# Experts over token rows grouped by expert, in 18 blocks of 384 rows, in place of every expert over every token

## The chip, the cores and the metric

The kernel runs on one core of a Trainium2 chip. The metric is the device time of one launch in microseconds (us), the median of several runs. A profile is one execution recorded by the hardware profiler; its span goes from the first instruction to the last.

In the views PE is TensorE's matmul and PEld its weight load, DVE is VectorE, ACT is ScalarE, POOL is GpSimd, SP is the engine that issues most of the DMAs; SPq is SP's issuing of DMAs.

## What is computed

Four batches of 512 tokens with 128 features go through a cross-attention layer (L0), a causal self-attention and a second cross-attention (all with 16 heads of 8, a residual and a layer norm), then a mixture of experts with residual and layer norm. The part that matters here:

```python
def _moe(x, rw, rb, w1, b1, w2, b2):          # E = 8 experts, D = 128, FF = 512, K = 2
    xf = x.reshape(T, D)                      # 2048 tokens
    router_weights = softmax(xf @ rw + rb)
    topw, topi = top_k(router_weights, K)
    topw = softmax(topw)
    combine = zeros((T, E)).at[arange(T)[:, None], topi].add(topw)
    h = gelu(einsum('td,edf->etf', xf, w1) + b1[:, None, :], approximate=False)
    eo = einsum('etf,efd->etd', h, w2) + b2[:, None, :]
    return einsum('etd,te->td', eo, combine)
x = layernorm(x + moe(x))
```

The reference runs all eight experts over all tokens and gives weight zero to the six that a token did not choose.

## The kernel before

The kernel has two parts, `attention` (lines 102 to 955) and `experts` (from line 964). Each engine has its own instruction stream; streams meet only in semaphores, and a `Block` ends with a barrier of all engines.

**Attention.** A unit is one layer of one batch; there are 12 (`UNITS`), the last four being the second cross-attention. Time is cut into slots of 16 heads. In slot k every engine works on the scores of unit k (for the row maxima), on the scores and exponentials of unit k-1, and on jobs of older and later units that the table `STEPS` (line 297) puts behind single heads. An entry ("stats", 2) behind head 8 means that behind head 8 of slot k the statistics of unit k-2 are made. All engines follow the same table, and all jobs that need TensorE share one PSUM bank (`JOB_BANKS`), so a job waits until the one before it was read out. Unit 11's output projection (Y), residual (line 721), statistics, standardisation, transposition (xT) and logits (line 756) stand alone in the last slot, since no younger unit is left.

SP sends, for each unit (loop at line 472 onward): the pieces of queries and keys to DRAM (`write`), the row maxima of heads 0 to 7 (`max_rows(u, 0)`), the stacked pieces of the next unit back (`stack`, two halves), and the maxima of heads 8 to 15 (`max_rows(u, 1)`, line 449). When the last stacks are free it loads the experts' weights w1 and w2, 2 MB each, into the memory of the stacks (lines 483 and 485). GpSimd loads small weights at the start (lines 251, 258, 507), and for each unit takes the power -1/2 of the variance and applies gamma and beta (`norm`, lines 497 to 503).

**Experts.** A first block splits the transposed tokens into a float32r head and remainder (lines 1040, 1059), and routes: softmax, the two largest of eight, their indices and shares (lines 1060 to 1090, all on VectorE but two exponentials). Then a hardware loop of two passes takes four experts each. A pass has 64 steps: expert, block of 512 tokens, and one of four chunks of 128 hidden features. Per step TensorE makes three products for the hidden layer (`first_product`, lines 1172 to 1174: head times head, head times remainder, remainder times head), ACT makes two Gelus of the result (lines 1156, 1157, the second rounded to float32r), VectorE takes the remainder (line 1130), and TensorE makes three products for the output (lines 1183 to 1185) three steps later. After four steps ACT adds the bias (`keep_out`, line 1145), TensorE transposes the block (`turn_out`, line 1193) and VectorE adds it to the tokens, times the share (`add_block`, line 1120). VectorE splits the weights of one expert at a time (`split_weights`, lines 1102 to 1109). GpSimd has nothing to do here. A last block makes the layer norm of all tokens on VectorE with one power on GpSimd (line 1238), and SP sends the four batches out (line 1244).

## Time and profile before

| what | us |
|---|---|
| median of 3 runs (lowest, highest) | 744.91 (744.38, 749.88) |
| span of the profiled execution | 741.7 |
| PE busy in it | 608.5 |
| DVE busy | 504.2 |
| ACT busy | 431.1 |
| POOL busy | 66.0 |

The page gives no time for the profiled execution beside its span; the runs' times hold the launch's work around the span as well. Busy shares are means over stages with different limits, so a stage is read from its own stretch. A matmul's recorded length overlaps the next one's; its rate is read from the distance of the starts.

### The profile page before, as it was taken

How to read it: one execution, taken by the hardware profiler on the slowest of the kernel's cores; microseconds unless marked ns; L12 is line 12 of the kernel's file. 1: busy time of each engine (PE TensorE's matmuls, PEld its weight loads, DVE VectorE, ACT ScalarE, POOL GpSimd, SP SyncE). 2: the span in 40 equal slices, each digit the busy share in tenths (PEclk: the TensorE clock that was granted, in tenths of full speed). 3: DMA queues.
4: the chain of work that ended last, by engine and by line, in shares of the span. 5: the costliest groups of instructions: out<-in, count | busy, mean ns of one | idle time of the engine just before them, and what ended most of it. 6: DMA issues, size and time to landing. Idle time of an engine off the chain costs nothing. (4 is left out here: it accounts for less than half of the span.)

```text
span 741.7 us, 12587 instructions
## 1 busy us (share of the span) xinstructions
PE 608.5 (82%) x4268; PEld 372.3 (50%) x4268; DVE 504.2 (68%) x1434; ACT 431.1 (58%) x849; POOL 66.0 (9%) x78
## 2 busy tenths in 40 slices
PE   3063979978899999999999889851999996999980
PEld 1031433433355655665544344331788885888860
DVE  4053758676979888887768778426676765677666
ACT  2011545653346665666766555622899995999960
POOL 4310011010010101001011011020000000000001
PEclk9999999997989999999999999975899998999995
DMA  3675252463452555433244341600000000000001
GB/s 78 105 93 87 58 87 53 64 104 72 75 77 68 80 75 88 67 58 53 54 63 80 70 73 20 210 20 0 0 1 1 1 0 0 0 0 0 0 0 57
DMA packets 57124, 38.80 MB, mean 52 GB/s; under 512 B 23587, under 2 KB 54795, under 8 KB 57068
## 3 DMA queue, kind: packets, MB, share of 16 engines
q1 hardware_dynamic: 56300, 37.17, 29.1%
q0 software_dynamic: 768, 0.92, 0.9%
q8 instruction: 30, 0.49, 0.3%
q14 instruction: 26, 0.21, 0.1%
HBM read 28.93 MB, written 8.32 MB: 50 GB/s over the span
## 5 line engine op out<-in xcount | busy, mean ns | idle before, releaser
L565 ACT ACTIVATE probs<-bank 128x512 f32<-128x512 f32 x352 | 181.4, 561 | 109.7 <-PE bank L832 73.5
L671 DVE TENSOR_REDUCE neg_max<-bank 128x2 f32<-128x320 f32 x256 | 111.7, 483 | 77.3 <-PE bank L801 76.9
L1130 DVE TENSOR_TENSOR h_lo<-hidden,h_hi 128x512 fp32r<-128x512 f32 x128 | 87.5, 689 | 63.8 <-ACT h_hi L1157 63.8
L667 DVE TENSOR_REDUCE neg_max<-bank 128x1 f32<-128x128 f32 (+3 forms) x256 | 108.2, 481 | 27.0 <-PE bank L805 26.9
L867 PE MATMUL bank<-probs,v_aug 128*32 128x512 f32 (+3 forms) x1024 | 120.3, 544 | 1.5 <-ACT probs L565 0.9
L801 PE MATMUL bank<-w 73*128 73x160 bf16 (+4 forms) x384 | 74.4, 279 | 41.5 <-DMA w<-mask_rows 28.1
L1156 ACT ACTIVATE hidden<-e_bank,b_e 128x512 f32<-128x512 f32 x128 | 89.3, 698 | 17.6 <-PE e_bank L1174 14.3
L1157 ACT ACTIVATE h_hi<-e_bank,b_e 128x512 fp32r<-128x512 f32 x128 | 89.3, 698 | 0.0
L801 PE MATMUL bank<-k_stack,q_stack 73*128 73x160 bf16 (+4 forms) x384 | 69.8, 261 | 16.5 <-DMA k_stack<-mask_rows 12.0
L1172 PE MATMUL e_bank<-x_hi,w_hi 128*128 128x512 f32 x128 | 54.2, 423 | 20.8 <-DVE w_lo L1109 20.8
L801 PEld LDWEIGHTS bank<-w 73*128 73x128 bf16 x384 | 34.6, 105 | 71.4 <-DMA w<-mask_rows 29.2
L805 PE MATMUL bank<-causal_q,ident 128*128 128x128 bf16 x256 | 54.1, 223 | 0.0
L801 PEld LDWEIGHTS bank<-k_stack,q_stack 73*128 73x128 bf16 x384 | 33.5, 100 | 39.7 <-DMA k_stack<-mask_rows 13.1
L1173 PE MATMUL e_bank<-x_lo,w_hi 128*128 128x512 f32 x128 | 51.3, 401 | 0.0
L1174 PE MATMUL e_bank<-x_hi,w_lo 128*128 128x512 f32 x128 | 51.1, 400 | 0.0
L1183 PE MATMUL e_bank<-h_hi,w_hi 128*128 128x512 f32 x128 | 50.2, 392 | 0.0
L1185 PE MATMUL e_bank<-h_lo,w_hi 128*128 128x512 f32 x128 | 50.0, 391 | 0.0
L1184 PE MATMUL e_bank<-h_hi,w_lo 128*128 128x512 f32 x128 | 50.0, 390 | 0.0
L826 PE MATMUL bank<-causal_k,ident 128*128 128x128 bf16 x256 | 49.7, 220 | 0.0
L497 POOL TENSOR_TENSOR rstd<-var,minus_half 128x4 f32<-128x4 f32 x12 | 12.2, 1019 | 312.7 <-DVE var L740 312.7
L1172 PEld LDWEIGHTS e_bank<-x_hi,w_hi 128*128 128x128 f32 x128 | 25.0, 195 | 25.4 <-DVE w_lo L1109 21.1
L1120 DVE SCALAR_TENSOR_TENSOR x<-e_bank,share_e,x 128x128 f32<-128x128 f32 x128 | 35.9, 342 | 2.7 <-PE e_bank L1193 2.7
(173 smaller groups left out, 931.2 us busy)
## 6 DMA issues: line engine op xcount, KB each, us to landing
w<-q_pieces SPq DMA_DIRECT2D x108, 64.0 KB
q_stack<-q_pieces SPq DMA_DIRECT2D x108, 64.0 KB
q_pieces<-pieces SPq DMA_DIRECT2D x36, 128.0 KB, 2.4
w<-k_pieces SPq DMA_DIRECT2D x12, 192.0 KB
k_stack<-k_pieces SPq DMA_DIRECT2D x12, 192.0 KB
w<-in_L_xattn_e_w SPq DMA_DIRECT2D x1, 2048.0 KB, 9.2
k_pieces<-pieces SPq DMA_DIRECT2D x12, 128.0 KB, 2.4
w<-k_pieces SPq DMA_DIRECT2D x24, 60.0 KB
```

The costliest lines, as they stand in the source:

```text
L565: act.activation(probs[:, h % 8, at:at + n], bank[B_BANKS[b_ready.index(u, i) % len(B_BANKS)]][:, 0:n], ACT.Exp)\
L667: last = dve.tensor_reduce(neg_max[c][:, q, h:h + 1], src[:, at:at + n_k], AX.X, ALU.max, negate=True)
L671: last = dve.tensor_reduce(neg_max[c][:, q:q + 2, h:h + 1], src[:, :].rearrange("p (t n) -> p t n", t=2)[:, :, 0:KCTX], AX.X, ALU.max, neg ...
L801: last = pe.matmul(dst[:, at:at + n_k], q_stack[c][0:ROWS_A, h, q * P:(q + 1) * P], k_stack[c][0:ROWS_A, h, 0:n_k], start=True, stop=l != ...
L805: last = pe.matmul(dst[:, at + n_k - P:at + n_k], ident16[:, :], causal_q[:, :], start=False, stop=True, skip_group_check=True)
L867: last = pe.matmul(bank[AV_BANK][PAD * j:PAD * (j + 1), q0:S], v_aug[c][:, kc, head, :], rhs, start=part == 0 and g % 2 == 0, stop=part == ...
L1130: dve.tensor_tensor(h_lo[:, r, :], hidden[:, r, :], h_hi[:, r, :].bitcast(F32), ALU.subtract)\
L1156: act.activation(hidden[:, n % RING, :], hid, ACT.Gelu, bias=bias).then_inc(hi_ready, 1)
L1157: act.activation(h_hi[:, n % RING, :], hid, ACT.Gelu, bias=bias).then_inc(hi_ready, 1)
L1172: pe.matmul(dst, w1_hi[par][:, f], x_hi[:, x], start=True, stop=False)
L1173: pe.matmul(dst, w1_hi[par][:, f], x_lo[:, x], start=False, stop=False)
L1174: pe.matmul(dst, w1_lo[par][:, f], x_hi[:, x], start=False, stop=True).then_inc(h_ready, 1)
```

## The change

Tokens are sorted by expert in DRAM, and the experts run over the sorted rows.

- Each batch's tokens get two more columns, token number and first expert (row width 130). A table in DRAM has room for 2304 rows per expert; SP fills it with zeros and an out-of-range token number by 21 DMAs of 1024 rows (532 KB each), three behind each of the stacks of units 2 to 8, ahead of `max_rows(u, 1)`.
- The routing goes into attention's table, three units behind (`route0`, `route1`, `rank`, `route2`), one batch at a time; `rank` counts by small matmuls how many earlier tokens chose the same expert, which gives each token's row. There is one slot more. After the last unit, VectorE makes a table of 18 blocks in 12 instructions: first row and expert of each.
- GpSimd sends each tile of 128 tokens to its two rows by indirect DMAs (`send`): 8 for a batch, 32 in all.
- The loop over experts becomes 18 blocks of 384 rows, written out. SP loads a block's rows by a row number that it loads into a register; TensorE transposes them; ACT, VectorE and GpSimd each load the block's expert number and split that expert's weights again for each block (heads on ACT, remainder of w1 on VectorE, of w2 on GpSimd). ACT makes one Gelu for each step, VectorE copies it to float32r and takes the remainder. The output, biased and transposed back, is scattered by three indirect DMAs of 128 rows into a second table with one row for each token and choice; out-of-range rows are dropped.
- At the end SP loads the two parts of each batch, VectorE adds them with their weights, and the layer norm runs by batch, beta added on GpSimd.

The diff, cut to its core (the body of `route1` and `route2` goes on in small instructions over 4 x 8 to 8 x 8 columns; each unit counts 25 of them):

```diff
+K2 = 2
+W_ROW = P + 2
+TOKEN, FIRST = P, P + 1
+BT = 384
+BTT = BT // P
+NBLK = (T_ALL * K2 - E) // BT + E
+PER_E = -(-T_ALL // BT)
+REGION = PER_E * BT
+SPARE = NBLK - T_ALL * K2 // BT
+FILL_ROWS, FILL_TIMES = 2, 4
+N_FILL = -(-(E * REGION + SPARE * BT) // (P * FILL_ROWS * FILL_TIMES))
+N_ROWS = N_FILL * P * FILL_ROWS * FILL_TIMES
+NOWHERE = 65536.0
+TABLE_STEPS = 12
...
-        SLOTS = UNITS + 2
+                    "xT": (xt_kept, 1), "logits": (r_taken, 1), "rank": (r_step, 23), "T0": (t_taken, 1), "T1": (t_taken, 2)}
+        SLOTS = UNITS + 3
...
+                 [("ctx", -1), ("T1", 2), ("route0", 3)],
...
+                 [("oT", 2), ("route1", 3)],
...
+                 [("Y", 2), ("cut max0", 0), ("rank", 3)],
+                 [("route2", 3), ("max0", 0), ("stats", 2)],
...
+                def fill_rows(a):
+
+                    if a == 0:
+                        sp.wait_ge(s_fill_made, 2)
+                    dst = kept.rows_dram.rearrange("(a p c r) w -> a p c (r w)", p=P, c=FILL_TIMES, r=FILL_ROWS)[a]
+                    src = fill[:, :, :].rearrange("p (o r) w -> p o (r w)", o=1).to_broadcast([P, FILL_TIMES, FILL_ROWS * W_ROW])
+                    sp.dma_start(dst, src).then_inc(s_filled, 16)
...
                         stack(u + 1, 0)
                         stack(u + 1, 1)
+                    if 1 <= u <= N_FILL // 3:
+                        for a in range(3 * (u - 1), 3 * u):
+                            fill_rows(a)
                     max_rows(u, 1)
...
+                def send(u):
+                    b = batch(u)
+                    x_new.wait(pool, u, 1)
+                    r_step.wait(pool, u, 25)
+                    if b == 0:
+                        pool.wait_ge(s_filled, 16 * N_FILL)
+                    for t in range(QC):
+                        for i in range(K2):
+                            pool.indirect_dma_start(
+                                out=kept.rows_dram[:, :], out_offset=bass.IndirectOffsetOnAxis(ap=place[:, b, i, t:t + 1], axis=0),
+                                in_=kept.x_rows[b][:, t, :], in_offset=None, bounds_check=N_ROWS - 1, oob_is_err=False,
+                            ).then_inc(kept.s_sent, 16)
+
                 for u in range(UNITS):
                     norm(u)
+                    if u > UNITS - B:
+                        send(u - 1)
+                send(UNITS - 1)
...
+                def route0(u):
+                    b, lg = batch(u), logits_of(u)
+                    r_taken.wait(dve, u, 1)
+                    dve.tensor_reduce(r_row[:, b, :], lg, AX.X, ALU.max).then_inc(r_step.sem, 1)
+                    r_step.wait(dve, u, 1)
+                    dve.tensor_tensor(lg, lg, row_of(b), ALU.subtract).then_inc(r_step.sem, 1)
...
+                def route1(u):
+                    b, lg = batch(u), logits_of(u)
+                    r_exp.wait(dve, u, 1)
+                    dve.tensor_reduce(r_row[:, b, :], lg, AX.X, ALU.add).then_inc(r_step.sem, 1)
+                    r_step.wait(dve, u, 3)
+                    dve.reciprocal(r_row[:, b, :], r_row[:, b, :]).then_inc(r_step.sem, 1)
+                    r_step.wait(dve, u, 4)
+                    dve.tensor_tensor(lg, lg, row_of(b), ALU.mult).then_inc(r_step.sem, 1)
+                    r_step.wait(dve, u, 5)
+                    ts = range(QC * b, QC * (b + 1))
+                    for t in ts:
+                        dve.max(top[:, t, :], kept.logits[:, t, :]).then_inc(r_step.sem, 1)
...
+                def route2(u):
+                    b = batch(u)
+                    r_exp.wait(dve, u, 2)
...
+                    rank_ready.wait(dve, u, 1)
...
+                    if u == UNITS - 1:
+                        block_table(job("rank", u)[:, QC * E:QC * E + E])
...
+                    if name == "rank":
+                        r_step.wait(pe, u, 19)
+                        mine = either[:, b, :, :].rearrange("p t e -> p (t e)")
+                        last = pe.matmul(dst[:, 0:QC * E], earlier[:, :], mine, start=True, stop=True, skip_group_check=True)
...
+STEPS = NBLK * FC
+X_BUFS = 3
+OUT_BUFS = 3
+B_BUFS = 4
...
+                sp.wait_ge(kept.s_table, TABLE_STEPS)
+                sp.wait_ge(kept.s_sent, 16 * K2 * T)
+                for j in range(NBLK):
+                    row = sp.value_load(kept.blk_row[0:1, j:j + 1], min_val=0, max_val=N_ROWS - BT)
+                    if j >= X_BUFS:
+                        sp.wait_ge(x_turned, j - X_BUFS + 1)
+                        sp.wait_ge(place_made, j - X_BUFS + 1)
+                    sp.dma_start(rows_in[j % X_BUFS][:, :, :],
+                                 kept.rows_dram[bass.ds(row, BT), :].rearrange("(t p) w -> p t w", p=P))\
+                      .then_inc(rows_there[j % X_BUFS], 16)
+                for c in range(OUT_BUFS):
+                    sp.wait_ge(y_sent[c], sent(c))
+                for b in range(B):
+                    for i in range(K2):
+                        at = i * T_ALL + b * S
+                        sp.dma_start(parts[b][:, i, :, :], part_dram[at:at + S, :].rearrange("(t p) d -> p t d", p=P))\
+                          .then_inc(parts_there[b], 16)
...
+                def rest_w1(j, e):
+                    dve.wait_ge(w1_hi_made, j + 1)
+                    dve.tensor_tensor(w1_lo[j % 2][:, :], w1[:, bass.ds(e, 1), :].rearrange("p o f -> p (o f)"),
+                                      w1_hi[j % 2][:, :].bitcast(F32), ALU.subtract).then_inc(w1_lo_made, 1)
+
+                def rest_x(j):
+                    dve.wait_ge(x_hi_made, j + 1)
+                    dve.tensor_tensor(x_lo[j % 2][:, :], bank[X_BANK][:, 0:BT], x_hi[j % 2][:, :].bitcast(F32), ALU.subtract)\
+                       .then_inc(x_lo_made, 1)
...
+                e = copy_bias(0)
+                rest_w1(0, e)
+                rest_x(0)
+                for n in range(STEPS):
+                    j, c, r = n // FC, n % FC, n % RING
+                    if c == 0:
+                        find_places(j)
+                    dve.wait_ge(gelu_done, n + 1)
+                    if n >= RING:
+                        dve.wait_ge(h_used, n - RING + 1)
+                    dve.tensor_copy(h_hi[:, r, :], hidden[:, r, :]).then_inc(hi_ready, 1)
+                    dve.wait_ge(hi_ready, n + 1)
+                    dve.tensor_tensor(h_lo[:, r, :], hidden[:, r, :], h_hi[:, r, :].bitcast(F32), ALU.subtract).then_inc(lo_ready, 1)
+                    if j + 1 < NBLK and c == 1:
+                        e = copy_bias(j + 1)
+                        rest_w1(j + 1, e)
+                    if j + 1 < NBLK and c == 2:
+                        rest_x(j + 1)
...
+                    dve.wait_ge(parts_there[b], 16 * K2)
+                    for t in range(QC):
+                        dve.scalar_tensor_tensor(x[b][:, t, :], parts[b][:, 0, t, :], weight[:, b, 0, t:t + 1], x[b][:, t, :],
+                                                 ALU.mult, ALU.add).then_inc(f_first, 1)
+                    for t in range(QC):
+                        dve.wait_ge(f_first, QC * b + t + 1)
+                        dve.scalar_tensor_tensor(x[b][:, t, :], parts[b][:, 1, t, :], weight[:, b, 1, t:t + 1], x[b][:, t, :],
+                                                 ALU.mult, ALU.add).then_inc(f_both, 1)
...
+                    if b >= 1:
+                        finish(b - 1)
...
+                def rest_w2(j):
+                    e = pool.value_load(kept.blk_e[0:1, j:j + 1], min_val=0, max_val=E - 1)
+                    pool.wait_ge(w2_hi_made, j + 1)
+                    pool.tensor_tensor(w2_lo[j % 2][:, :], w2[:, bass.ds(e, 1), :].rearrange("p o f -> p (o f)"),
+                                       w2_hi[j % 2][:, :].bitcast(F32), ALU.subtract).then_inc(w2_lo_made, 1)
+
+                def send_out(j):
+                    pool.wait_ge(place_made, j + 1)
+                    pool.wait_ge(y_kept, j + 1)
+                    for t in range(BTT):
+                        pool.indirect_dma_start(
+                            out=part_dram[:, :], out_offset=bass.IndirectOffsetOnAxis(ap=place[:, j, t:t + 1], axis=0),
+                            in_=y_rows[j % OUT_BUFS][:, t, :], in_offset=None, bounds_check=K2 * T_ALL - 1, oob_is_err=False,
+                        ).then_inc(y_sent[j % OUT_BUFS], 16)
...
+                for j in range(NBLK):
+                    if j >= 2:
+                        send_out(j - 2)
+                    if j + 1 < NBLK:
+                        rest_w2(j + 1)
+                send_out(NBLK - 2)
+                send_out(NBLK - 1)
...
+                def top_w1(j):
+                    e = act.value_load(kept.blk_e[0:1, j:j + 1], min_val=0, max_val=E - 1)
+                    if j >= 2:
+                        act.wait_ge(h_ready, FC * (j - 1))
+                    act.copy(w1_hi[j % 2][:, :], w1[:, bass.ds(e, 1), :].rearrange("p o f -> p (o f)")).then_inc(w1_hi_made, 1)
+                    return e
...
+                    act.activation(hidden[:, r, :], bank[H_BANKS[n % len(H_BANKS)]][:, 0:BT], ACT.Gelu,
+                                   bias=bias[j % B_BUFS][:, c:c + 1]).then_inc(gelu_done, 1)
+                    more = j + 1 < NBLK
+                    if c == 0 and more:
+                        e = top_w1(j + 1)
+                    if c == 2:
+                        if more:
+                            top_x(j + 1)
+                        if j >= 2:
+                            keep_rows(j - 2)
+                    if c == 3:
+                        if j >= 1:
+                            keep_out(j - 1)
+                        if more:
+                            top_w2(j + 1, e)
...
+                    for t in range(BTT):
+                        last = pe.transpose(bank[X_BANK][:, t * P:(t + 1) * P], rows_in[c][:, t, 0:P], ident[:, :])
+                    last.then_inc(x_turned, 1)
...
+                turn_in(0)
+                for n in range(STEPS + LEAD):
+                    if n < STEPS:
+                        first_product(n)
+                        if n % FC == 1 and n // FC + 1 < NBLK:
+                            turn_in(n // FC + 1)
+                    if n >= LEAD:
+                        second_product(n - LEAD)
+                        if (n - LEAD) % FC == 2 and n - LEAD > FC:
+                            turn_out((n - LEAD) // FC - 1)
+                turn_out(NBLK - 1)
```

## Rows read from the trace of the kernel before

**Rows 1.** Windows by stage: busy us (instructions) by engine, clock, DMA share, GB/s.

```profile
core 0: us, PE busy (x) PEld busy (x) DVE busy (x) ACT busy (x) POOL busy (x), PEclk, DMA share, GB/s
10.00:487.50 477.50, 405.48 (x3328) 207.26 (x3332) 333.04 (x942) 248.14 (x547) 58.05 (x63) 0.97 0.46 77
487.50:504.20 16.70, 7.87 (x44) 5.38 (x36) 4.44 (x19) 2.05 (x3) 3.54 (x3) 0.66 0.01 1
504.20:519.70 15.50, 0.00 (x0) 0.00 (x0) 12.24 (x87) 3.95 (x7) 0.00 (x0) 0.50 0.00 1
519.70:617.50 97.80, 96.96 (x448) 79.56 (x448) 64.53 (x146) 86.91 (x145) 0.00 (x0) 0.98 0.00 1
622.50:719.00 96.50, 96.33 (x444) 78.94 (x444) 64.23 (x145) 86.24 (x144) 0.00 (x0) 0.98 0.00 0
719.00:741.70 22.70, 0.66 (x4) 0.42 (x4) 14.76 (x52) 0.56 (x1) 2.91 (x1) 0.56 0.16 47
```

**Rows 2.** Timeline of PE in the first pass: start us, us, what.

```profile
544.85 0.39 PE L1185 MATMUL e_bank<-h_lo,w_hi 128*128 128x512 f32 x1
...
546.67 0.39 PE L1185 MATMUL e_bank<-h_lo,w_hi 128*128 128x512 f32 x1
...
548.04 0.39 PE L1185 MATMUL e_bank<-h_lo,w_hi 128*128 128x512 f32 x1
```

**Rows 3.** Lines by form: count, busy us, mean ns, idle before and releaser.

```profile
L1130 DVE TENSOR_TENSOR h_lo<-hidden,h_hi 128x512 fp32r<-128x512 f32 x128 | 87.5, 689 | 63.8 <-ACT h_hi L1157 63.8
L1156 ACT ACTIVATE hidden<-e_bank,b_e 128x512 f32<-128x512 f32 x128 | 89.3, 698 | 17.6 <-PE e_bank L1174 14.3
L1120 DVE SCALAR_TENSOR_TENSOR x<-e_bank,share_e,x 128x128 f32<-128x128 f32 x128 | 35.9, 342 | 2.7 <-PE e_bank L1193 2.7
L499 POOL TENSOR_TENSOR x<-z,rows 128x512 f32<-128x512 f32 x12 | 15.2, 1270 | 34.8 <-DVE z L748 34.8
L823 PE MATMUL bank<-w 76*128 76x512 bf16 x32 | 12.3, 383 | 0.0
L823 PE MATMUL bank<-w 76*128 76x384 bf16 x32 | 10.5, 328 | 0.0
L1102 DVE CAST w_hi<-w 128x512 fp32r x8 | 3.4, 421 | 2.2 <-PEq L1207 1.4 <-PEq L1036 0.8
L1238 POOL TENSOR_TENSOR rstd_e<-var_e,minus_half 128x16 f32<-128x16 f32 x1 | 2.9, 2909 | 224.0 <-DVE var_e L1222 224.0
L652 DVE TENSOR_TENSOR rest<-qk,pieces 128x160 f32<-128x160 f32 x8 | 2.6, 320 | 0.0
```

**Rows 4.** Timeline of POOL and DVE near the start: start us, us, what.

```profile
17.34 0.54 POOL L258 DMA_DIRECT2D rows<-in_L_xattn_ln_b  x1
...
17.86 0.71 POOL L507 DMA_DIRECT2D w<-in_L_xattn_ca_wq  x1
...
18.03 0.43 DVE L654 CAST pieces<-rest 128x512 bf16<-128x512 f32 x1
```

**Rows 5.** Timeline from attention's last unit to the first expert product.

```profile
495.21 0.69 DVE L721 TENSOR_TENSOR y<-bank,x 128x512 f32<-128x512 f32 x1 [3.73 <-PE bank L924]
...
503.95 0.19 DVE L756 TENSOR_TENSOR logits<-bank,router_b 128x32 f32<-128x32 f32 x1 [4.07 <-PE bank L938]
...
519.76 0.80 PE L1172 MATMUL e_bank<-x_hi,w_hi 128*128 128x512 f32 x1 [15.84 <-DVE w_lo L1109]
```

**Rows 6.** DMA issues: KB each, median us to landing.

```profile
w<-in_L_xattn_e_w SPq DMA_DIRECT2D x1, 2048.0 KB, 9.2
...
out<-result SPq DMA_DIRECT2D x4, 256.0 KB, 2.3
```

**Rows 7.** Timeline of SP's DMA issues, and one window, in a self-attention slot.

```profile
218.19 0.77 SPq L449 DMA_DIRECT2D w<-max_t  x1
...
226.00:228.00 2.00, 2.00 (x16) 0.77 (x8) 1.93 (x4) 0.97 (x3) 0.00 (x0) 1.00 0.13 29
...
239.41 0.77 SPq L449 DMA_DIRECT2D q_stack<-max_t  x1
```

More of the change, by code:

```diff
@@ L85, in __init__ @@
         self.minus_half = sb("minus_half", [P, T])
-        self.x = [sb(f"x{b}", [P, QC, P]) for b in range(B)]
+        self.x_rows = [sb(f"x{b}", [P, QC, W_ROW]) for b in range(B)]
+        self.x = [x[:, :, 0:P] for x in self.x_rows]
         self.x_t = [sb(f"x_t{b}", [P, S]) for b in range(B)]
@@ L93, in __init__ @@
         self.logits = sb("logits", [P, T, E])
+        self.weight = sb("weight", [P, B, K2, QC])
+        self.blk_row = sb("blk_row", [P, NBLK], I32)
+        self.blk_e = sb("blk_e", [P, NBLK], I32)
+        self.blk_ef = sb("blk_ef", [P, NBLK])
+        self.rows_dram = nc.dram_tensor("token_rows", (N_ROWS, W_ROW), F32, kind="Internal").ap()
+        self.s_sent = ctx.enter_context(nc.semaphore("s_sent"))
+        self.s_table = ctx.enter_context(nc.semaphore("s_table"))
         self.b1 = sb("b1", [P, E, FC])
@@ L139, in attention @@
         one_rows = sb("one_rows", [PIECES, S], BF16)
+        fill = sb("fill", [P, FILL_ROWS, W_ROW])
+        e_iota = sb("e_iota", [P, E])
+        e_row = sb("e_row", [P, E])
+        earlier = sb("earlier", [P, P], BF16)
+        every = sb("every", [P, P], BF16)
+        thresholds = sb("thresholds", [P, PER_E])
+        upto = sb("upto", [P, E, E])
+        j_iota = sb("j_iota", [P, NBLK])
+        r_row = sb("r_row", [P, B, QC])
+        top = sb("top", [P, T, 8])
+        top_at = sb("top_at", [P, T, 8], U32)
+        top_e = sb("top_e", [P, B, K2, QC])
+        behind = sb("behind", [P, B, QC])
+        behind_exp = sb("behind_exp", [P, B, QC])
+        weight_sum = sb("weight_sum", [P, B, QC])
+        chosen = sb("chosen", [P, B, K2, QC, E])
+        either = sb("either", [P, B, QC, E], BF16)
+        either_sum = sb("either_sum", [P, B, E], BF16)
+        ranked = sb("ranked", [P, B, QC, E])
+        rank_of = sb("rank_of", [P, B, K2, QC, E])
+        place = sb("place", [P, B, K2, QC], U32)
+        n_blk = sb("n_blk", [P, E])
+        blk_end = sb("blk_end", [P, E])
+        blk_start = sb("blk_start", [P, NBLK])
+        blk_in = sb("blk_in", [P, NBLK])
+        blk_at = sb("blk_at", [P, NBLK])
         x_res = kept.x
@@ L976, in sem, with two @@
             return ctx.enter_context(nc.semaphore(name))
+        def two(name, shape, dt=F32):
+            return [sb(f"{name}{c}", shape, dt) for c in range(2)]
         ident, minus_half = kept.ident, kept.minus_half
[L979 to L981 removed]
+        x, gamma, beta, weight = kept.x, kept.gamma, kept.beta, kept.weight
         w1 = kept.w1[:, :].rearrange("p (e f) -> p e f", e=E)
         w2 = kept.w2[:, :].rearrange("p (e f) -> p e f", e=E)
[L984 to L1002 removed]
+        w1_hi, w1_lo, w2_hi, w2_lo = (two(n, [P, FF], F32R) for n in ("w1_hi", "w1_lo", "w2_hi", "w2_lo"))
+        bias = [sb(f"bias{c}", [P, FC + 1]) for c in range(B_BUFS)]
+        rows_in = [sb(f"rows_in{c}", [P, BTT, W_ROW]) for c in range(X_BUFS)]
+        x_hi, x_lo = two("x_hi", [P, BT], F32R), two("x_lo", [P, BT], F32R)
+        hidden = sb("hidden", [P, RING, BT])
+        h_hi = sb("h_hi", [P, RING, BT], F32R)
+        h_lo = sb("h_lo", [P, RING, BT], F32R)
+        e_out = sb("e_out", [P, 2, BT])
+        y_rows = [sb(f"y_rows{c}", [P, BTT, P]) for c in range(OUT_BUFS)]
+        second_of = [sb(f"second_of{c}", [P, BTT]) for c in range(X_BUFS)]
+        place = sb("place_e", [P, NBLK, BTT], U32)
+        parts = [sb(f"parts{b}", [P, K2, QC, P]) for b in range(B)]
         stats = sb("stats_e", [P, T, 2, 3])
@@ new lines, in experts, with sent @@
+        y_kept = sem("y_kept")
+        y_sent = [sem(f"y_sent{c}") for c in range(OUT_BUFS)]
+        parts_there = [sem(f"parts_there{b}") for b in range(B)]
+        f_first = sem("f_first")
+        f_both = sem("f_both")
+        f_step = sem("f_step")
+        s_rstd = sem("s_rstd")
+        s_z = sem("s_z")
+        s_scaled = sem("s_scaled")
+        s_result = sem("s_result")
+        s_out = sem("s_out")
+        def sent(c):
+            return 16 * BTT * len(range(c, NBLK, OUT_BUFS))
```

517 lines of the change are left out of this document (290 added, 227 removed).

## The prediction

> **What bounds the kernel now.** I read the stretches first: the whole run cut where the work changes [rows 1]. Attention and projections fill the first 487.5 us, with TensorE busy 85% (405.5 of 477.5) and its clock at 0.97. From 487.5 to 504.2 the last unit runs alone, one engine after the other. From 504.2 to 519.7 VectorE routes all tokens (12.2 us busy, TensorE none). Then come the experts: two passes of 97.8 and 96.5 us with a 5 us gap for the loop's barrier, and TensorE busy over 99% in each; ACT has 89%, VectorE 66%, GpSimd nothing. A tail of 22.7 us, VectorE alone, ends the run. So 237.5 us lie behind 504.2, of which 194.3 are bound by TensorE. The timeline of TensorE in the middle of a pass [rows 2] gives its rate: a step of six 512-column products takes 1.37 us (0.228 each), one with the four transposes 1.82 (0.114 each), a block of four steps 3 x 1.37 + 1.82 = 5.93 us; 32 blocks make 190. The attention's slots are left as they were but for small additions, so the sum is made behind 504.2.
>
> The span is 741.7 us and the median of the runs 744.9: 3.2 us lie around the span, and I add them at the end.
>
> **What goes.** The routing block (15.5 us), both passes with their gap (199.3) and the old tail (22.7).
>
> **Experts.** Every token goes to two of eight experts. The new loop runs 18 blocks of 384 rows, 6912, where the old one ran 8 x 2048 = 16384: 42%. The 18 are fixed, so data can't change the time, and that the change does less than it says is no case. Each engine's work for one block:
> - TensorE: 24 products of 384 columns. From 512 to 384 columns the bfloat16 products of line 823 lose 0.055 us [rows 3], so 0.228 - 0.055 = 0.173 each, 4.15 us; six transposes (three in, three out) at 0.114 are 0.68. Sum 4.85.
> - ACT: four Gelus instead of eight, two output copies, x_hi, and now w1_hi and w2_hi, in every block. A 512-column one takes 0.698 busy [rows 3], but nine of them fitted into 5.93 us in the old loop, so they overlap and start 0.66 apart at most; I take 0.6, and 0.5 for 384 columns: 2 x 0.6 + 7 x 0.5 = 4.7.
> - VectorE: ACT's second Gelu becomes a copy here. Four copies at 0.36 (0.421 for 512), four remainders at 0.555 (0.689 for 512, 0.320 for 160: 1.05 ns a column), w1_lo 0.69, x_lo 0.555, four tiny ones at 0.14 (the routing's 87 in 12.24 us) [rows 1, 3]: 5.5 busy. Instructions that stand ready overlap a little, so 5.0 to 5.5.
> - GpSimd: w2_lo like the 1.27 us addition of line 499 [rows 3], and three scatters of 128 rows. No row shows a scatter. A plain DMA of 128 rows issued there holds GpSimd for 0.54 us, one 0.71 [rows 4]; a scatter has to read 128 row numbers besides. The longest instruction of GpSimd, 2.91 us for 2048 powers [rows 3], is the far bound. I take 1.1, twice the plain one, since the number of rows is the same: 3.3 + 1.27 = 4.6.
>
> So the four engines lie between 4.6 and 5.5 us, VectorE on top, with TensorE no longer alone. In the old loop the others hid under TensorE; four nearly equal engines that hand on to each other through rings of three or four cost more than the longest. I take 5.6 us, and 0.3 for the register loads of the expert's number (one each on ACT, VectorE and GpSimd per block; no row has one: from nothing, since the queue behind has work, to 1). 18 x 5.9 = 106. The bounds are 4.85 (TensorE alone) and what GpSimd makes of it, below. TensorE would be busy 82%, about attention's 85%, where the clock was 0.97, so I count no loss.
>
> VectorE and GpSimd now work side by side, which they did not in the old loop. In the trace a VectorE cast of 0.43 us ran inside a GpSimd DMA issue of 0.71; the same kind of cast in the expert loop, with GpSimd idle, took 0.421 [rows 3, 4]. So there is no hold on VectorE, and at most 0.17 us on GpSimd. The Trainium skill, "SBUF — State Buffer", section "Who interferes with whom", says otherwise: the two share one pair of ports as an exclusive lock, and a VectorE copy in a two-port mode, or one with two SBUF inputs against a GpSimd reader, blocks the other for the whole instruction. By the row the sum gets nothing; by the rule it is the second rival.
>
> **Up to the first product.** The routing of three of the four last units moves into attention's slots: 25 counted instructions each. In the last slot alone they stand in VectorE's queue between the steps of the serial chain. VectorE waits 3.7 us there for TensorE's product [rows 5], which takes the first part (about 3 us); the second part stands ahead of the statistics and waits for the ranks from TensorE: 2.5 us. The two earlier slots I give 2 us together, since the score maxima queue behind and TensorE waits for these. 0 to 10 are the bounds. The table fill writes 21 x 0.53 MB. The 2 MB weights landed in 9.2 us [rows 6], 228 GB/s, so a fill takes 2.3 us, seven groups of three 7 us each; at the output's 0.25 MB in 2.3 us it would be 14. They queue on SP ahead of the second row of maxima, at 218.2 for the unit shown, due half a slot later, at 239.4 [rows 7]. The rings fall to a share of 0.13 at 226 [rows 7], and 226 + 7 = 233 is in time, 226 + 14 = 240 barely not. So 1 us, bounds 0 to 10. Logits then stand at 504.0 + 2 + 2.5 + 1 = 509.5 [rows 5].
>
> The last unit's routing is serial: 25 dependent instructions at 0.2 (0.14 plus the hand-over), one trip to TensorE and two to ACT, 1.2: 515.7. Then GpSimd issues its last eight scatters, 8.8 us, but the eight before them start only behind the last normalisation, near 507.8, and end at 516.6, so the last one is issued at 525.4. The block table, 12 more on VectorE, 2.4 us, is hidden under them. Landing 2.5 (the output's 2.3 [rows 6]), block end and register load 1.3, the load of the first rows 2.4, transposes, split and first remainder 1.8: first product at 533.4, where it was 519.8 [rows 5]. GpSimd's cost is on the path here: at 0.54 a scatter the first product stands at 528.0, at 2.2 near 551.
>
> **After the last product.** Before: 22.7 us. The loop's 106 and 3 for the clock's cold start and the last steps end at 642.4. Then bias, transposes and copy 1.7, three scatters 3.3, landing 2.5, and the first pair of parts back 3.4: 10.9. VectorE had 14.8 us in the old tail [rows 1]. It keeps 10.8 (four additions of 0.69 go to GpSimd, four late block sums go), gains 32 accumulations of 0.342 [rows 3] that overlap to about 0.28, 9 us, and three more sets of small statistics, 3: 22.8. GpSimd's last addition 1.3, output 2.8: 27. So 38 us, 15 more than before.
>
> **Sum.** 533.4 + 106 + 3 + 38 = 680 us of span, 683 with what lies around it. 199 us of loop became 106; routing and scatters eat 14 of it, the tail 15.
>
> **Rivals.**
> 1. Faster: TensorE stays the bound. Its 4.85 us a block and a scatter at the plain DMA's 0.54 give 18 x 1.05 = 19 less in the loop, 5.4 less ahead and 1.7 less behind: 654 of span, 657. For it: the old loop lost nothing to the other engines [rows 1]. Against: VectorE's sum is above TensorE's.
> 2. Less gain: VectorE and GpSimd exclude each other. If GpSimd's subtraction holds VectorE in each block, 18 x 1.27 = 23 more: 706. If every scatter does too, 18 x 4.6 = 83: 766. For it: VectorE has more than 4 us of copies and two-input subtractions per block, so they must meet. Against: the cast of [rows 4].
> 3. Slower: GpSimd is the bound. With d for one scatter, a block takes 3d + 1.57, which decides from d = 1.44 on; with 16 d ahead of the loop and 3 d behind it the span is 582 + 73 d. It passes the old one at d = 2.2. At 2.5 it is 764, 767 in time. For it: 86 scatters all stand in one queue, GpSimd's software has to read every row number, and its power over 16 columns took 2.91. Against: a plain DMA of as many rows takes a quarter of 2.2.
>
> **How the numbers follow.** 1% of this time, 7.4 us, is about what the measurement tells from no change. The forecast, 665 to 700, gets 0.57; the first rival 0.14; the second's smaller form 0.13, to 730; its larger form and the third share 0.16, of which 0.04 (d near 2.2) stays near the old time. So faster 0.57 + 0.14 + 0.13 = 0.84, same 0.04, slower 0.12. The range, 652 to 735, takes in the first two rivals and leaves about a tenth on each side. The bounds of the unknown costs, summed (fills and slots 17 more, register loads 13), stay inside it.
>
> **What would show it.** In the new profile: the loop's stretch of about 106 us with VectorE near 90% and TensorE near 82%; the scatters' mean on GpSimd at 1.1; first product near 533; the last scatter to the end 34 us. A scatter over 2.2 us, or VectorE's 0.55 us remainders stretched beside GpSimd's work, makes it wrong on the slow side; TensorE above 95% in the loop on the fast side. Fills show wrong if TensorE waits for the rows of maxima in the first seven slots.

## The result, and the profile after

The changed kernel takes 723.9 us (median of four runs, 720.6 to 730.8) against 745.5 for the kernel before on the same chip: a ratio of 0.972, 95% interval 0.968 to 0.977. It is faster, as forecast, but by 21.6 us where 62 were forecast. The profiled execution has a span of 718.8 us; the prediction's sum for it was 680.

The stretches of the changed kernel, cut where its work changes. The columns are those of [rows 1].

```profile
core 0: us, PE busy (x) PEld busy (x) DVE busy (x) ACT busy (x) POOL busy (x), PEclk, DMA share, GB/s
10.00:487.50 477.50, 404.15 (x3298) 206.78 (x3298) 341.35 (x995) 244.65 (x544) 62.70 (x69) 0.96 0.52 102
487.50:505.00 17.50, 10.15 (x74) 4.95 (x73) 8.22 (x50) 5.71 (x12) 10.65 (x11) 0.85 0.10 32
505.00:519.00 14.00, 3.37 (x23) 2.87 (x23) 7.88 (x46) 1.21 (x3) 10.39 (x11) 0.50 0.10 33
519.00:540.50 21.50, 0.93 (x4) 0.53 (x4) 1.61 (x5) 2.27 (x4) 9.63 (x10) 0.50 0.20 57
...
540.40:674.20 133.80, 104.19 (x534) 94.60 (x534) 118.53 (x249) 79.78 (x158) 71.74 (x64) 0.91 0.15 39
674.20:718.80 44.60, 0.63 (x4) 0.31 (x3) 24.07 (x92) 1.06 (x2) 15.94 (x16) 0.54 0.26 71
```

The two passes of [rows 1], 194 us and a gap, became one loop of 133.8 us; 109 were forecast. Up to 487.5 TensorE has done the same work as in [rows 1], 404 us here and 405 there. In the loop VectorE is the fullest engine, 118.5 of 133.8 us (89%), and TensorE has only 78%. The sum had given VectorE 5.0 to 5.5 us a block, 90 to 99 us for 18. So some 20 us of VectorE's time have no entry in it. The groups of the loop (count, busy us, mean ns, idle before) say where they are:

```profile
L1369 DVE CAST h_hi<-hidden 128x384 fp32r<-128x384 f32 x72 | 40.9, 568 | 7.4 <-ACT hidden L1498 7.3
L1371 DVE TENSOR_TENSOR h_lo<-hidden,h_hi 128x384 fp32r<-128x384 f32 x72 | 46.1, 640 | 2.5
L1344 DVE TENSOR_TENSOR place_e<-second_of,rows_in 128x3 uint32<-128x3 f32 x18 | 6.8, 378 | 0.6
L1335 DVE TENSOR_TENSOR x_lo<-e_bank,x_hi 128x384 fp32r<-128x384 f32 x18 | 9.9, 550 | 2.8 <-ACT x_hi L1469 2.8
L1416 POOL TENSOR_TENSOR w_lo<-w,w_hi 128x512 fp32r<-128x512 f32 x18 | 23.4, 1299 | 21.3 <-ACT w_hi L1463 21.1
L1423 POOL DMA_INDIRECT expert_rows<-y_rows,place_e x54 | 56.5, 1046 | 52.3 <-ACT y_rows L1483 39.0 <-issue 13.3
```

The remainder of x takes 0.55 us, as the sum had it, and the scatter 1.05, where 1.1 was taken. GpSimd waits for ACT, so it is no bound. But the copies of h_hi, put at 0.36 us, average 0.568, and h_lo 0.640 against 0.555. A mean hides what happens. One block on the timeline (start us, us, engine, line, operation), VectorE and GpSimd only:

```profile
590.94 0.97 POOL L1423 DMA_INDIRECT expert_rows<-y_rows,place_e  x1 [0.30 <-issue]
...
591.34 2.12 DVE L1369 CAST h_hi<-hidden 128x384 fp32r<-128x384 f32 x1 [0.32 <-ACT hidden L1498]
...
591.92 1.31 POOL L1416 TENSOR_TENSOR w_lo<-w,w_hi 128x512 fp32r<-128x512 f32 x1
...
593.49 0.56 DVE L1371 TENSOR_TENSOR h_lo<-hidden,h_hi 128x384 fp32r<-128x384 f32 x1
...
593.97 0.35 DVE L1369 CAST h_hi<-hidden 128x384 fp32r<-128x384 f32 x1
```

The copy that starts at 591.34 ends at 593.46, just behind GpSimd's subtraction (593.23); the next one takes 0.35. Seventeen of the eighteen subtractions have such a held instruction of 1.07 to 2.23 us beside them, whichever VectorE was at: nine times h_hi, four times h_lo, twice place_e (0.16 us elsewhere) and twice a copy of four columns. What VectorE loses, TensorE waits for: its waits in the loop (us in total, times, longest) are nearly all for x_lo, which stands in VectorE's queue behind the held instructions (the first line below). The second line is a single wait ahead of the loop, for the first rows.

```profile
PE e_bank L1537 <- DVE x_lo L1335: 28.7, 18, 2.6
PE e_bank L1525 <- DMA rows_in<-token_rows: 23.3, 1, 23.3
```

### The profile page after: what moved, and what is told of

It reads as the page before. It is cut to its first block and busy times, and to the rows that moved or that the text cites. A ratio compares the mean times of both kernels' runs of the same rounds, so it can differ in the third digit from the quotient of the medians.

```text
span 718.8 us, 12284 instructions
## 1 busy us (share of the span) xinstructions
PE 524.5 (73%) x3938; PEld 310.7 (43%) x3938; DVE 509.1 (71%) x1468; ACT 336.5 (47%) x724; POOL 184.7 (26%) x204
## 5 line engine op out<-in xcount | busy, mean ns | idle before, releaser
L587 POOL TENSOR_TENSOR rstd<-var,minus_half 128x4 f32<-128x4 f32 x12 | 12.3, 1023 | 303.6 <-DVE var L858 303.6
L1423 POOL DMA_INDIRECT expert_rows<-y_rows,place_e x54 | 56.5, 1046 | 52.3 <-ACT y_rows L1483 39.0
L1498 ACT ACTIVATE hidden<-e_bank,bias 128x384 f32<-128x384 f32 x72 | 42.2, 586 | 51.2 <-PE e_bank L1539 50.7
L1537 PE MATMUL e_bank<-x_hi,w_hi 128*128 128x384 f32 x72 | 29.9, 415 | 28.7 <-DVE x_lo L1335 28.7
L1371 DVE TENSOR_TENSOR h_lo<-hidden,h_hi 128x384 fp32r<-128x384 f32 x72 | 46.1, 640 | 2.5
L1369 DVE CAST h_hi<-hidden 128x384 fp32r<-128x384 f32 x72 | 40.9, 568 | 7.4 <-ACT hidden L1498 7.3
L1050 PE MATMUL bank<-q_stack,k_stack 76*128 76x512 bf16 (+3 forms) x128 | 35.3, 302 | 0.5 <-ACT probs L671 0.5
L1050 PE MATMUL bank<-w 76*128 76x512 bf16 (+3 forms) x128 | 35.3, 301 | 0.0
L620 POOL DMA_INDIRECT token_rows<-x,place x32 | 31.4, 981 | 9.3 <-issue 8.5
L1094 PEld LDWEIGHTS bank<-probs,v_aug 128*32 128x32 f32 x1024 | 20.8, 110 | 28.5 <-issue 18.9
L1550 PE MATMUL e_bank<-h_hi,w_hi 128*128 128x384 f32 x72 | 28.0, 389 | 2.0 <-issue 1.8
```

The source lines that it names most:

```text
L1050: pe.matmul(dst[:, at:at + S - P * kc], k_stack[c][0:ROWS_B, h, kc * P:(kc + 1) * P], q_stack[c][0:ROWS_B, h, kc * P:S], start=True, stop= ...
L1094: last = pe.matmul(bank[AV_BANK][PAD * j:PAD * (j + 1), q0:S], v_aug[c][:, kc, head, :], rhs, start=part == 0 and g % 2 == 0, stop=part == ...
L1369: dve.tensor_copy(h_hi[:, r, :], hidden[:, r, :]).then_inc(hi_ready, 1)
L1371: dve.tensor_tensor(h_lo[:, r, :], hidden[:, r, :], h_hi[:, r, :].bitcast(F32), ALU.subtract).then_inc(lo_ready, 1)
L1423: pool.indirect_dma_start(out=part_dram[:, :], out_offset=bass.IndirectOffsetOnAxis(ap=place[:, j, t:t + 1], axis=0), in_=y_rows[j % OUT_B ...
L1537: pe.matmul(dst, w1_hi[i][:, f], x_hi[i][:, :], start=True, stop=False)
```

## The experiments

Three theories stood against each other. A: GpSimd's two-input subtraction holds VectorE. B: the scatters hold it. C: nothing holds it in earnest, and the order of the steps, with x_lo late in VectorE's queue, sets the pace. Here a hold means that an instruction of VectorE takes longer while GpSimd works. "Loop" below is the time from the start of the first expert product to the start of the last; in the changed kernel it is 133.5 us (540.48 to 673.95). Ratios are to the kernel before on the same chip, where it took 741 to 747 us.

**Move the subtraction to VectorE**, behind h_lo of a block's first step.

```diff
-                def rest_w2(j):
-                    pool.tensor_tensor(w2_lo[j % 2][:, :], ...
+                def rest_w2(j, e):
+                    dve.tensor_tensor(w2_lo[j % 2][:, :], ...
```

> The split of w2 (w2_lo) moves from GpSimd to VectorE, nothing else. Theory A: GpSimd's two-input subtraction of 1.3 us holds VectorE's copies and subtractions while it runs; in the changed kernel the h_hi copies took 0.568 us on average where the shortest are 0.35, the h_lo 0.640 against 0.56, place_e 0.378 against 0.16, together 1.4 us a block, 25 us in 18 blocks. Then the loop loses 25 us and gains 18 x 0.69 = 12 on VectorE: about 711 us, h_hi copies at 0.35 to 0.36. Theory B: the scatters' issue on GpSimd, not the subtraction, holds VectorE: the copies stay near 0.57 and the time rises by 12 to about 736. Theory C: the order of the steps (x_lo late in VectorE's queue) sets the block's 7.45 us: between 724 and 736.

Ratio 0.955 (0.950 to 0.961), 705.9 us; loop 119.6. VectorE got 12.3 us of work more (18 at 0.684) and the loop became 13.9 shorter, so the move freed 26 us.

```profile
L1375 DVE CAST h_hi<-hidden 128x384 fp32r<-128x384 f32 x72 | 27.9, 388 | 6.8 <-ACT hidden L1497 6.8
```

No copy takes over 0.52 us now, and h_lo is back at 0.558. Theory B is out, and a pure C too, by which work added to VectorE could only have cost time.

**Leave the subtraction out from the third block on.**

```diff
+                    if j < 2:
                         pool.tensor_tensor(w2_lo[j % 2][:, :], ...
```

> GpSimd splits w2 for the first two blocks only; later blocks use those two remainders (the remainder of w2 is left out of the computation from block 2 on). GpSimd keeps its 54 scatters and computes nothing else in the loop. Theory A (the subtraction holds VectorE): h_hi at 0.35, h_lo at 0.56, the loop 25 us shorter, about 699 us. Theory B (the scatters hold it): the copies stay at 0.57, 720 to 724 us. Theory C (order of x_lo): VectorE's instructions shorten as in A, but its idle time grows and less than 10 us are gained.

Ratio 0.943 (0.936 to 0.950), 697.4 us; loop 111.3. The same stretch as above:

```profile
536.60:648.20 111.60, 94.02 (x534) 86.90 (x534) 96.06 (x248) 79.43 (x158) 51.38 (x48) 0.97 0.18 47
```

VectorE's busy time fell from 118.5 to 96.1 us, by 22.4, and the stretch from 133.8 to 111.6, by 22.2: one for one, with VectorE's idle time as it was (15.3 and 15.5 us). TensorE waits for w2_lo in neither trace, so no wait of that kind went away with it. Beside VectorE the scatters are left, and one subtraction at the start of the loop. One copy of h_hi takes 1.18 us beside that subtraction, and 14 of the 72 take 0.59 to 0.63 beside a scatter, where 0.35 is usual: about 4 us in the loop are the scatters' share. This is theory A, near its price of 25 us.

**A copy in place of the subtraction.**

```diff
-                    pool.tensor_tensor(w2_lo[j % 2][:, :], w2[...], w2_hi[...], ALU.subtract)
+                    pool.tensor_copy(w2_lo[j % 2][:, :], w2[...])
```

> GpSimd copies w2 into w2_lo instead of subtracting (the remainder of w2 is left out, a wrong value stands in its place): one input instead of two. If only a two-input instruction of GpSimd holds VectorE, the h_hi copies fall to 0.35 us and the time to about 699; if any GpSimd instruction on SBUF does, each block keeps a hold as long as the copy, and the time falls in proportion to the copy's duration (at 0.65 us, half of 1.3: about 711).

A single run: 709.6 us (the kernel before: 740.7), loop 118.4. A typical block:

```profile
592.04 0.84 DVE L1369 CAST h_hi<-hidden 128x384 fp32r<-128x384 f32 x1 [0.20 <-ACT hidden L1498]
592.69 0.66 POOL L1416 CAST w_lo<-w 128x512 fp32r x1
592.92 0.84 DVE L1371 TENSOR_TENSOR h_lo<-hidden,h_hi 128x384 fp32r<-128x384 f32 x1
```

GpSimd's copy takes 0.66 us, and two instructions of VectorE are longer beside it, by 0.49 and 0.28. So one input is not free. The loop is 7.1 us longer than without any work of GpSimd on w2, against 22.2 for the subtraction, and the time is near the 711 of the second outcome expected. The h_lo ends 0.42 us behind the copy, as held h_lo of the changed kernel end 0.41 to 0.43 behind the subtraction. The h_hi stands beside the end of a scatter as well, and the two are not separated there.

**x_lo one step earlier.** The transposes, ACT's x_hi and VectorE's x_lo of the next block move up by one step of four.

```diff
-                        if n % FC == 1 and n // FC + 1 < NBLK:
+                        if n % FC == 0 and n // FC + 1 < NBLK:
                             turn_in(n // FC + 1)
...
                     if j + 1 < NBLK and c == 1:
+                        rest_x(j + 1)
                         e = copy_bias(j + 1)
```

> The next block's rows are transposed, rounded and their remainder x_lo taken one step (of four) earlier; GpSimd keeps the subtraction. Theory C: TensorE's 28.7 us of waits for x_lo in the loop set the time, so most of them go: about 700 us. Theory A: VectorE, held by GpSimd, has 118 of 134.5 us busy, and only its idle 16 us can go: 708 to 724; the waits for x_lo turn into waits for h_lo.

Ratio 0.959 (0.952 to 0.967), 711.2 us; loop 124.0. 9.5 us came from VectorE's idle time; its hold stayed and met another instruction.

```profile
L1344 DVE TENSOR_TENSOR place_e<-second_of,rows_in 128x3 uint32<-128x3 f32 x18 | 23.4, 1301 | 0.6
```

Three columns, 0.16 us of work, at a mean of 1.30: what is held depends on where VectorE stands when the subtraction comes. So the order matters too, beside A and not in its place.

**Both edits.**

> Both edits of the first runs at once: w2_lo on VectorE, and the next block's x_lo one step earlier. In the run with w2_lo on VectorE alone the loop took 119.6 us between first and last expert product, VectorE had 6.4 us of instructions in 6.6 us of a block, and TensorE waited 26.6 us for x_lo. Theory A (VectorE's own work is now the bound): only its idle time can go, about 10 us, loop 109 to 113, time about 697. Theory C (order of x_lo sets the pace): TensorE's 26.6 us go, loop about 95, time about 681.

Ratio 0.937 (0.932 to 0.942), 697.8 us; loop 105.9, a little below theory A's 109 to 113 and far from C's 95. VectorE is busy 100.6 of 106.1 us, so it is the bound by its own work now, and TensorE's wait for x_lo is 8.6 us.

**Two of four h_hi from a second Gelu on ACT**, on top of both edits.

```diff
+                    if c in (1, 3):
+                        act.activation(h_hi[:, r, :], bank[...][:, 0:BT], ACT.Gelu, bias=...)
```

> As the run with both edits, and h_hi of two of four steps comes from a second Gelu on ACT straight into float32r, as in the kernel before, in place of VectorE's copy. VectorE loses 2 x 0.36 us a block, ACT gains 2 x 0.58. If VectorE is the bound the loop falls by 18 x 0.7 = 13 us, to about 99 or where ACT's 5.6 us a block end it (101): time about 686. If the chain through x_lo is the bound, nothing falls, and ACT's extra work makes it longer.

Ratio 0.931 (0.925 to 0.938), which can't be told from the run without it; loop 101.2, 4.7 us less and not 13. The stretch shows why:

```profile
539.40:640.80 101.40, 92.94 (x534) 86.32 (x534) 90.81 (x230) 95.38 (x194) 47.28 (x47) 0.98 0.19 52
```

ACT has 95.4 of 101.4 us. The work went from one full engine to the next: TensorE (92.9), VectorE (90.8) and ACT are now nearly level, and GpSimd, with scatters alone, has 47.3.

**The remainders of all experts once, ahead of the loop.** ACT and VectorE stand idle while the last scatters are issued; there ACT rounds w1 and w2 of all experts and VectorE takes the 16 remainders, into space that attention no longer uses. In the loop SP brings a block's two.

```diff
+                        sp.dma_start(dst[j % 3][:, :].bitcast(F32), lo[:, bass.ds(e, 1), :]...)
-                        rest_w1(j + 1, e)
```

> The remainders of w1 and w2 of all eight experts are taken once, on VectorE, while the last scatters are issued ahead of the loop; in the loop SP brings a block's two remainders (0.5 MB) by DMA from SBUF to SBUF, and no engine subtracts them there. x_lo is early as before. VectorE: 4 x 0.36 + 4 x 0.56 + 0.55 + 0.7 = 4.9 us a block, TensorE 4.9, ACT 4.5. If instructions are what bounds, the loop takes about 95 to 100 us and the time is about 682. If 0.5 MB a block of DMA beside rows and scatters is late, TensorE waits for the remainders and the loop takes more than 110.

> As the run with the remainders by DMA, and h_hi of one step of four by a second Gelu on ACT. VectorE 4.6, ACT 5.05, TensorE 4.9 us a block. If TensorE's own products are then the bound (the first rival of the prediction, 4.85 us a block), the loop takes about 90 to 95 us and the time is about 678; if the hand-overs cost more than the longest engine, nothing is gained over the run without it.

Ratios 0.916 (0.912 to 0.920) and 0.910 (0.903 to 0.918), 680.9 and 678.5 us; loops 89.4 and 89.3. The second one's stretch:

```profile
543.00:632.60 89.60, 89.33 (x534) 86.39 (x534) 76.15 (x213) 84.88 (x176) 49.48 (x47) 0.98 0.50 162
```

TensorE is busy 89.3 of 89.6 us: 4.96 us a block, near the 4.85 of the first rival. The second Gelu brought the loop nothing more, since TensorE was busy 88.9 of 89.6 us without it too.

The remainders have a price ahead of the loop. Beside VectorE's subtractions, which follow each other without a gap, four of the last scatters take 1.50 us instead of 0.97, so the last one is issued 20.2 us behind the start of the logits, where it is 17.9 in the kernels without this step. The hold goes the other way here.

```profile
523.35 0.68 DVE L1029 TENSOR_TENSOR probs<-w,k_stack 128x512 fp32r<-128x512 f32 x1
523.38 1.50 POOL L628 DMA_INDIRECT token_rows<-x,place  x1 [0.30 <-issue]
```

**Put the subtraction beside x_lo**, in the changed kernel, in two runs.

```diff
                     pool.wait_ge(w2_hi_made, j + 1)
+                    if j >= 1:
+                        pool.wait_ge(lo_ready, FC * (j - 1) + 3)
```

> The changed kernel with one added wait: GpSimd starts its subtraction of the next block's w2 when VectorE has done h_lo of the third step, so that it begins together with x_lo, whose first operand lies in PSUM. In the changed kernel the held instructions (h_hi, h_lo, place_e, a bias copy) all had their operands in SBUF. If the hold spares an instruction that reads PSUM, x_lo stays at 0.55 us and only the h_hi or h_lo behind it is held, by some 0.7 us instead of 1.8: about 10 us less, 710 to 714. If whatever VectorE has in flight is held, x_lo takes 1.3 to 2 us and the time stays at 720 to 724.

Ratio 0.970 (0.967 to 0.974), as the changed kernel; loop 135.4. Only in the first two blocks, where GpSimd has no scatters yet, did the two come together (x_lo 0.55, the h_hi behind it 1.36); after that GpSimd came to the subtraction behind its scatters. A miss, so the next run also puts rest_w2 ahead of send_out in GpSimd's queue.

> The run before left its question open: GpSimd came to the subtraction late, behind its three scatters, and never beside x_lo. Here the subtraction also stands ahead of the scatters in GpSimd's queue, so that GpSimd is idle before it and starts it with x_lo (PSUM and SBUF operands). If the hold spares instructions that read PSUM, x_lo stays at 0.55 us and the h_hi behind it takes about 1.1 us: the hold falls from 1.5 us a block to about 0.8, time about 712. If anything in flight is held, x_lo takes 1.3 us or more and the time stays within 716 to 726.

Ratio 0.961 (0.951 to 0.970), 712.9 us; loop 121.6. The interval touches that of the run before, so the gain is read from the loop. Nearly all blocks are now alike:

```profile
602.91 0.55 DVE L1335 TENSOR_TENSOR x_lo<-e_bank,x_hi 128x384 fp32r<-128x384 f32 x1
603.24 1.28 POOL L1418 TENSOR_TENSOR w_lo<-w,w_hi 128x512 fp32r<-128x512 f32 x1 [1.47 <-ACT w_hi L1465]
603.38 1.35 DVE L1369 CAST h_hi<-hidden 128x384 fp32r<-128x384 f32 x1
```

The hold is 1.0 us (1.35 for 0.35) in place of 1.8, and starts with the subtraction; 0.8 were expected. The loop is 12 us shorter than in the changed kernel, as the first outcome had it; 6.7 of them are VectorE's busy time (111.9 for 118.5), the rest idle time that the new order took away.

Whether x_lo is spared because it reads PSUM stays open: in one of the first blocks an h_hi, SBUF to SBUF, that had begun 0.28 us ahead was not held either, so it may be enough to have begun before GpSimd starts from idle. The changed kernel's tail has the same: an accumulation within SBUF that began 0.16 us ahead of GpSimd's addition of beta took 0.35, and the next one 1.27. For other instructions than x_lo the traces say more. In attention of the kernel before, reductions that read PSUM (`bank`) kept their 0.48 us beside an addition, also where they began 0.24 us into it (first pair of lines). And in the changed kernel's tail GpSimd's power over 4 columns, 1.08 us long, held none of the four accumulations within SBUF beside it: 1.14 us for the four, as without GpSimd (second pair). So what holds is not any two-input instruction of GpSimd.

```profile
128.83 0.88 DVE L671 TENSOR_REDUCE neg_max<-bank 128x2 f32<-128x320 f32 x2
129.00 1.27 POOL L499 TENSOR_TENSOR x<-z,rows 128x512 f32<-128x512 f32 x1 [2.30 <-DVE z L748]
...
691.89 1.14 DVE L1389 SCALAR_TENSOR_TENSOR x<-parts,weight,x 128x128 f32<-128x128 f32 x4
692.06 1.08 POOL L1446 TENSOR_TENSOR rstd_e<-var_e,minus_half 128x4 f32<-128x4 f32 x1 [8.84 <-DVE var_e L1406]
```

**A tail without GpSimd's additions**, on the last kernel of the loop's series.

```diff
-                        dve.tensor_scalar(x[b][:, t, :], ..., ALU.subtract, ALU.mult)
+                        act.activation(x[b][:, t, :], x[b][:, t, :], ACT.Identity, bias=gap2[...], scale=rstd[...])
...
-                    pool.tensor_tensor(result[b][:, :, :], x[b][:, :, :], g, ALU.add)
+                    dve.tensor_tensor(result[b][:, :, :], x[b][:, :, :], g, ALU.add)
```

> As the run with the remainders by DMA and one second Gelu, with a new tail: the four standardisations a batch go from VectorE to ACT, and the four additions of beta from GpSimd to VectorE, so that GpSimd has no two-input instruction of 512 columns anywhere behind attention. In the changed kernel's tail three groups of VectorE took 2.0 us beside these additions where they take 1.14 elsewhere. VectorE's part of a batch falls from 6.4 us to about 5.1: the stretch from the first accumulation to the end falls from 30.6 to about 26 us, time about 674. If VectorE's instructions are not what sets the tail, it stays at 30 us.

Ratio 0.903 (0.897 to 0.908), 673.4 us. From the first accumulation to the end 24.0 us (646.86 to 670.9) in place of 30.6; about 26 were expected. The edit also finishes each batch one batch later, and what each of the three parts gave is not separated. This is the best version found, 10% below the kernel before and 7% below the changed one.

## Why the prediction was right and wrong

The direction and the mechanism of the gain were right: 18 fixed blocks of 384 rows, with VectorE on top at 89% of the loop (near 90% forecast) and TensorE at 78% (82%). Four nearly level engines were not seen: ACT was busy 79.8 us of the 133.8 and GpSimd 71.7. The step that failed is the one on VectorE and GpSimd side by side: "So there is no hold on VectorE", which gave the sum nothing. The runs show a hold of 22.2 us in the loop, and the second rival's smaller form had its price, 18 x 1.27 = 23. It was given 0.13 where it deserved to be the forecast; the time lies above the 665 to 700 of the forecast and within the 730 of that rival. That the price fits so well is in part luck: the 17 held instructions lost 27 us between them, 1.6 each and not 1.27, and without the subtraction the scatters, which lengthen hardly anything else in the changed kernel, take some 4 us of that back.

The error was in the choice of the row. [rows 4] has a cast of VectorE beside a DMA issue of GpSimd, and the conclusion was drawn for GpSimd's arithmetic. The attention of the kernel before does have GpSimd's 1.27 us additions beside VectorE, but there VectorE works on reductions whose input lies in PSUM. Only one cast within SBUF, of 32 columns, meets the last 0.16 us of one addition (0.20 us, 0.18 elsewhere). So that trace held no row that decides the case, and the cost should have been bounded from both sides, 0 and 23 us, with the middle taken. The rule that the prediction cited against itself, the Trainium skill, "SBUF — State Buffer", section "Who interferes with whom", says that VectorE and GpSimd share a pair of ports as an exclusive lock for the length of an instruction; the trace of the changed kernel agrees that the hold lasts to the end of GpSimd's instruction, with a copy of 0.35 us that took 2.12 and ended 0.23 us behind the subtraction. Why that copy was held though its record begins 0.58 us ahead of the subtraction's stays open. The rival's larger form, in which every scatter holds VectorE too, had 83 us; the scatters' part was about 4 us in the loop without the subtraction.

The sum, term by term, for the profiled span of 718.8 us against 680.4:

- Logits of the last unit: 509.5 forecast, 510.9 measured (506.3 to 516.9 over the profiles of all these kernels, so attention's end varies by more than the three small terms put there).
- First product: 533.4 forecast, 540.5 measured, 7.1 late. Two terms make it. One is the issue: the last two batches' scatters began at 509.61, not 507.8, and come every 1.28 us (0.97 busy and 0.30 to the next), so the last is issued at 528.8 and not 525.4. The other is from there to the first product: 11.6 us in place of 8.0, and 11.4 to 11.8 in every kernel of this study.

```profile
509.61 1.06 POOL L620 DMA_INDIRECT token_rows<-x,place  x1 [0.17 <-POOL x L593]
510.97 0.97 POOL L620 DMA_INDIRECT token_rows<-x,place  x1 [0.30 <-issue]
...
528.84 0.97 POOL L620 DMA_INDIRECT token_rows<-x,place  x1 [0.30 <-issue]
...
535.81 2.75 SPq L1301 DMA_DIRECT2D rows_in<-token_rows  x3
...
540.48 0.69 PE L1537 MATMUL e_bank<-x_hi,w_hi 128*128 128x384 f32 x1 [1.16 <-DVE x_lo L1335]
```

The rows are first asked for 7 us behind the last scatter's issue; landing, the block's end and the register load were put at 3.8 together. In the trace the last scatter lands at 531.1, the engines leave the block's end at 534.6, and SP issues 1.2 us later; what takes the 3.5 us in between stays open.

- Loop: 106 and 3 forecast, 133.5 measured. The hold is 22.2 of the excess of 24.5. Without it (the run that leaves the subtraction out) the loop takes 111.3, so the rest of the loop, put at 109 with its hand-overs and register loads, was sized to 2%.
- Tail: 38 forecast, 44.8 measured. The last nine scatters stand in one queue, 1.28 us apart, and the first accumulation comes 14.2 us behind the last product instead of about 11. From there to the end it is 30.6 instead of 27, and the hold is in this too: accumulations of 1.14 us take 2.06 beside GpSimd's addition of beta, twice, and the last standardisation 1.97 for 1.11.

```profile
688.18 1.14 DVE L1389 SCALAR_TENSOR_TENSOR x<-parts,weight,x 128x128 f32<-128x128 f32 x4 [14.74 <-DMA parts<-expert_rows]
...
697.35 2.06 DVE L1389 SCALAR_TENSOR_TENSOR x<-parts,weight,x 128x128 f32<-128x128 f32 x4
...
697.52 1.22 POOL L1431 TENSOR_TENSOR result<-x,beta 128x512 f32<-128x512 f32 x1 [0.71 <-DVE x L1354]
```

Of the rest: the fills took 8.8 us each from issue to landing, not 2.3, but TensorE has no wait for a row of maxima in the trace, so they are hidden as forecast. (The DMA view: KB, median us.)

```profile
token_rows<-fill SPq DMA_DIRECT2D x21, 520.0 KB, 8.8
rows_in<-token_rows SPq DMA_DIRECT2D x18, 195.0 KB, 2.5
```

The third rival, GpSimd as the bound, fell: a scatter costs 1.28 with its issue, under the 1.44 from which it would decide. The first rival, TensorE as the bound, did not hold here, but the runs with the remainders by DMA reach its loop. The clock, for which no loss was counted, was 0.91 in the loop against 0.97 in the run without the subtraction. In five stretches, four of them beside or just behind a wait of 2.5 or 2.6 us for x_lo, it fell to the lower of its two levels, 1.2 GHz, as in this one:

```profile
598.80:601.70 2.90, 2.90 (x14) 2.71 (x12) 2.71 (x3) 1.32 (x3) 2.06 (x2) 0.51 0.30 72
```

TensorE was not the bound, and VectorE's idle time is the same with and without the subtraction, so no term of its own shows for the clock; it sits in TensorE's 104 us of busy time, which are 94 without the subtraction.

## What to carry to other kernels

Before work is put on an engine that looks free, look for a row in which that engine does the same kind of work beside the same kind of neighbour; a DMA issue is no row for arithmetic, and a neighbour that reads PSUM is none for one that copies within SBUF. If there is none, the price to allow for is the duration of the guest's instruction on the neighbour, per block; here single holds were 0.7 to 1.9 us for 1.3, and GpSimd's powers over 4 columns held nothing. And where the engines are level, moving a piece from one to the next gains little; taking it out of the loop (the remainders, once) gave 16 us of loop where the move gave 5, for 2.3 us ahead of it.

## What the runs showed that was not expected

A hold mostly costs more where GpSimd comes to its subtraction straight from a scatter. In 13 of 15 such blocks of the changed kernel it was 1.5 to 1.9 us (2.13 for 0.35) with a subtraction of 1.3: the VectorE instruction that began 0.4 to 0.7 us ahead of the subtraction's record was held. In the other two a copy that began with the subtraction lost 1.2. From idle a hold is 0.7 to 1.1. A one-input copy of GpSimd of 0.66 us made two instructions of VectorE longer, by 0.77 together, and the first of them ended while GpSimd's copy still ran. VectorE holds GpSimd too: a scatter's issue of 0.97 us took 1.50 beside subtractions of VectorE that follow each other. A fill of 520 KB beside attention's own transfers landed in 8.8 us, where 2048 KB landed in 9.2 in [rows 6].
